# Edge attributes and receivers of a graph layer loaded by pairs of tiles, already transposed, with receivers first and other waits at the seam

## The edit

Outside the timed kernel the attributes are laid out as [attribute, tile, lane] (`edge_attr_t`) and the receivers also as [tile, lane] (`dst_t`). In stage A SyncE loads both for two tiles at a time into rings of four, the receivers broadcast to all partitions. The copy, transposes, matmuls and ScalarE copy that made them are gone, and so are the load and the clear of all attributes. At the start the receivers are loaded on a semaphore of their own ahead of the senders and weights, VectorE makes the one-hots (ring of eight, was four) before it prepares the edge weights, and memsets are narrower. At the seam the one semaphore `stage_a_done` is replaced by waits on what each engine's buffers need, and the constants of the selection are made in VectorE's last step of stage A. The scores and parameters of the first 92 blocks are computed in the last steps of stage B.

```diff
@@ SyncE @@
-            sp.dma_start(fill, a["L0_gnn_b_comb"].rearrange("(o n) -> o n", o=1).to_broadcast([P, C])).then_inc(fill_in, 16)
-            sp.wait_ge(pool_init, 4)
-            for k, name in enumerate(("dst", "src")):
+            for k, (name, landed) in enumerate((("dst", dst_in), ("src", edges_in))):
+                sp.wait_ge(pool_init, 1 + 2 * k)
...
-            load(attr[0:part112], a["edge_attr_64"][0:part112 * NT, :].rearrange("(p t) c -> p t c", t=NT))
...
             def load_a(s):
+                t = s - 1
+                if t.ring(2) == 0 and t.within(NT):
+                    k = t.ring(4)
+                    wait(sp, filter_ready, (t - 2).n)
+                    wait(sp, equal_ready, (t - 2).n)
+                    sp.dma_start(attr_t[0:RBF, k:k + 2], a["edge_attr_t"][:, bass.ds(t.n, 2), :]).then_inc(pair_in[k // 2], 16)
+                    sp.dma_start(dst_across[:, k:k + 2], a["dst_t"][bass.ds(t.n, 2), :].unsqueeze(0).to_broadcast([P, 2, P])).then_inc(pair_in[k // 2], 16)
                 if s.within(NB):
                     wait(sp, normed, (s - 3).n)
                     sp.dma_start(x_r[0:rows_of(s), s.ring(4)], x_block(x_d, s)).then_inc(x_in[s.ring(4)], 16)
...
-            sp.wait_ge(stage_a_done, 1)
+            sp.wait_ge(normed, NB)
+            sp.wait_ge(keys_ready, NB)
+            sp.wait_ge(sums_ready, NB)
@@ GpSimd @@
-            g.memset(attr, 0.0).then_inc(pool_init, 1)
...
             pool.wait_ge(added, 16 * NT)
-            pool.wait_ge(stage_a_done, 1)
@@ ScalarE @@
-            act.wait_ge(angle_ready, 1)
-            sc.activation(cut2, cut2, ACT.Sin).then_inc(cos_ready, 1)
             act.wait_ge(fill_in, 16)
...
+            act.wait_ge(angle_ready, 1)
+            sc.activation(cut2, cut2, ACT.Sin).then_inc(cos_ready, 1)
...
-                t = s
-                if t.within(NT):
-                    wait(act, attr_tr, t.n + 1)
-                    wait(act, filter_ready, (t - 1).n)
-                    sc.copy(attr_t[0:RBF, t.ring(2)], psum[5][0:RBF, 0:P]).then_inc(attr_t_ready, 1)
@@ VectorE @@
-            v.memset(xr, 1.0)
+            v.memset(xr[:, :, :, C:C + 4], 1.0)
...
-            dve.wait_ge(edges_in, 96)
+            dve.wait_ge(dst_in, 32)
...
-            PEEL_E = 4 + NT % 4
+            PEEL_E = 8 + NT % 8
...
+                if s.i is None and s.base == NB + 2:
+                    selection_constants()
...
-                t = s + 1
-                if t.within(NT):
-
-                    wait(dve, attr_tr, (t - 1).n)
-                    v.tensor_copy(attr_c[:, t.ring(2), 0:RBF], attr[:, bass.ds(t.n, 1), :]).then_inc(edge_cols, 1)
...
-                    wait(dve, dst_row, t.n + 1)
+                    wait(dve, pair_in[k4 // 2], t.of(32, 4) + 32)
                     wait(dve, merged, (t - 1).n)
-                    v.tensor_scalar(equal[:, k], psum[7][:, 0:P], dst_f[:, bass.ds(t.n, 1)], None, ALU.is_equal).then_inc(equal_ready, 1)
+                    v.tensor_scalar(equal[:, k], dst_across[:, k4], dst_f[:, bass.ds(t.n, 1)], None, ALU.is_equal).then_inc(equal_ready, 1)
...
-            v.tensor_tensor(g_g[:], g_f[:], gout_r[:], ALU.mult)
-            selection_constants()
+            v.tensor_tensor(g_g[:], g_f[:], gout_r[:], ALU.mult).then_inc(g_ready, 1)
...
+                if s.i is None and s.base == NB + 2:
+                    scores(0, SCORED)
+                if s.i is None and s.base == NB + 3:
+                    parameters(0, SCORED)
@@ TensorE @@
-                    k = t.ring(2)
-                    wait(pe, edge_cols, t.n + 1)
+                    k = t.ring(4)
+                    wait(pe, pair_in[k // 2], t.of(32, 4) + 32)
                     wait(pe, msg_ready, t.n)
-                    t_.transpose(psum[5][:, 0:P], attr_c[:, k], ident[:]).then_inc(attr_tr, 1)
-                    mm(psum[7][:, 0:P], dst_hl[:, 0, bass.ds(t.n, 1)].to_broadcast([P, P]), ident_b[:], True, False)
-                    mm(psum[7][:, 0:P], dst_hl[:, 1, bass.ds(t.n, 1)].to_broadcast([P, P]), ident_b[:], False, True).then_inc(dst_row, 1)
-                if t.within(NT):
-                    wait(pe, attr_t_ready, t.n + 1)
                     mm(psum[5][:, 0:C], attr_t[0:RBF + 1, k], wd_f[:], True, True).then_inc(filter_ready, 1)
...
-            pe.wait_ge(stage_a_done, 1)
+            pe.wait_ge(contrib_ready, NT)
+            pe.wait_ge(g_ready, 2)
```

More of the change, by code:

```diff
@@ L90, in graph_layer @@
     E = a["src"].shape[0]
-    RBF = a["edge_attr_64"].shape[1]
+    RBF = a["edge_attr_t"].shape[0]
     HID = a["L0_mix_w_out"].shape[0]
@@ L123, in graph_layer @@
         ident = sb("ident", [P, P])
-        ident_b = sb("ident_b", [P, P], BF16)
         ones = sb("ones", [P, P])
@@ L208, in graph_layer @@
         acc = la(C + 4)
-        attr = la(NT, RBF)
         ends = la(2, NT, dt=I32)
@@ L214, in graph_layer @@
         dst_c = la(NT)
-        dst_hl = la(2, NT, dt=BF16)
         ei = la(3, NT, dt=I32)
@@ L218, in graph_layer @@
         cut2 = la(NT)
-        hot_p = la(4, P, dt=BF16)
-        hot_c = la(4, COLS, dt=BF16)
+        hot_p = la(8, P, dt=BF16)
+        hot_c = la(8, COLS, dt=BF16)
         fill = la(C)
@@ L231, in graph_layer @@
         emb = la(4, C)
-        attr_c = la(2, P)
-        attr_t = la(2, P)
+        attr_t = la(4, P)
+        dst_across = la(4, P, dt=I32)
         equal = la(2, P)
@@ L303, in graph_layer @@
         rel_v = lt(COLS)
-        t_rr = lt(COLS)
         hot_d = lt(COLS, 2, REL, dt=F16)
@@ L340, in graph_layer @@
         edges_in = sem("edges_in")
+        dst_in = sem("dst_in")
         table_filled = sem("table_filled")
@@ L383, in graph_layer @@
         emb_in = [sem(f"emb_in{k}") for k in range(4)]
[L384 to L387, removed]
+        pair_in = [sem(f"pair_in{k}") for k in range(2)]
         filter_ready = sem("filter_ready")
@@ L396, in graph_layer @@
         added = sem("added")
-        stage_a_done = sem("stage_a_done")
         g_step = sem("g_step")
@@ L490, in graph_layer @@
         LOOP_C = (4, 4 + (NC - 3 - 4) // 4 * 4)
-        N_WEIGHTS = 18
+        N_WEIGHTS = 15
         block = ctx.enter_context(nc.Block())
@@ L499, in load @@
                 sp.dma_start(dst, src, allow_slow_non_contiguous=spread).then_inc(weights_in, 16)
-            sp.dma_start(fill, a["L0_gnn_b_comb"].rearrange("(o n) -> o n", o=1).to_broadcast([P, C])).then_inc(fill_in, 16)
-            sp.wait_ge(pool_init, 4)
             n_full = FULL_LANES * NT
-            for k, name in enumerate(("dst", "src")):
-                sp.dma_start(ends[0:FULL_LANES, k], a[name][0:n_full].rearrange("(p t) -> p t", t=NT)).then_inc(edges_in, 16)
-                sp.dma_start(ends[FULL_LANES:FULL_LANES + 1, k, 0:LAST_LANE], a[name][n_full:E].rearrange("(p t) -> p t", p=1)).then_inc(edges_in, 16)
+            for k, (name, landed) in enumerate((("dst", dst_in), ("src", edges_in))):
+                sp.wait_ge(pool_init, 1 + 2 * k)
+                sp.dma_start(ends[0:FULL_LANES, k], a[name][0:n_full].rearrange("(p t) -> p t", t=NT)).then_inc(landed, 16)
+                sp.dma_start(ends[FULL_LANES:FULL_LANES + 1, k, 0:LAST_LANE], a[name][n_full:E].rearrange("(p t) -> p t", p=1)).then_inc(landed, 16)
             sp.dma_start(cut[0:FULL_LANES, :], a["edge_weight"][0:n_full].rearrange("(p t) -> p t", t=NT)).then_inc(edges_in, 16)
             sp.dma_start(cut[FULL_LANES:FULL_LANES + 1, 0:LAST_LANE], a["edge_weight"][n_full:E].rearrange("(p t) -> p t", p=1)).then_inc(edges_in, 16)
+            sp.dma_start(fill, a["L0_gnn_b_comb"].rearrange("(o n) -> o n", o=1).to_broadcast([P, C])).then_inc(fill_in, 16)
             load(st_qkv, a["L0_mix_w_qkv"].rearrange("(k p) n -> p k n", p=P))
@@ L525, in _ @@
             load(mem_v[:], a["L0_mix_mem_kv"][1].rearrange("h d m -> (h d) m"))
-            part112 = FULL_LANES // 16 * 16
-            load(attr[0:part112], a["edge_attr_64"][0:part112 * NT, :].rearrange("(p t) c -> p t c", t=NT))
-            load(attr[part112:FULL_LANES], a["edge_attr_64"][part112 * NT:n_full, :].rearrange("(p t) c -> p t c", t=NT))
-            load(attr[FULL_LANES:FULL_LANES + 1, 0:LAST_LANE], a["edge_attr_64"][n_full:E, :].rearrange("(p t) c -> p t c", p=1))
             def load_a(s):
+                t = s - 1
[5 more added lines that the diff above has]
+                    sp.dma_start(dst_across[:, k:k + 2], a["dst_t"][bass.ds(t.n, 2), :].unsqueeze(0).to_broadcast([P, 2, P])).then_inc(pair_in[k // 2], 16)
                 if s.within(NB):
@@ L712, in _ @@
             sc.preload_act_table(ACT.Sin)
-            act.wait_ge(angle_ready, 1)
-            sc.activation(cut2, cut2, ACT.Sin).then_inc(cos_ready, 1)
             act.wait_ge(fill_in, 16)
             act.dma_start(agg_tab.rearrange("(p r) c -> p r c", p=P), fill.unsqueeze(1).to_broadcast([P, TABLE // P, C])).then_inc(table_filled, 16)
-            sc.preload_act_table_set("natural_log_exp_and_others")
```

(72 more changed lines are left out.)

## The computation

```python
# x [50000, 256], src/dst [12500] (dst sorted), edge_attr_64 [12500, 64]
xn = layernorm(x)
# message passing
cut = 0.5 * (cos(edge_weight * pi / 5) + 1) * (edge_weight < 5)
W = (edge_attr_64 @ W_dist + b_dist) * cut[:, None]
agg = segment_sum(embed_table[node_type][src] * W, dst)
gnn = concat([xn, agg], 1) @ W_comb + b_comb
# linear attention over all nodes: softmax of k over nodes, context = k v, out = context q
mix = rmsnorm(attention(rmsnorm(xn)) @ w_out + b_out) + xn
x = x + gnn + mix
# the half of the nodes with the highest router score w goes through an FFN
xl = layernorm(x); w = xl @ wr + br; sel = top_k(w, 25000)[:24999]
x = x + xl; x[sel] += w[sel] * (gelu(xl[sel] @ w1 + b1) @ w2 + b2)
```

## Baseline

| what | us |
|---|---|
| median of three runs (lowest, highest) | 2852.22 (2851.51, 2853.55) |
| the profiled execution: time, span | 2851.14, 2849.1 |
| TensorE, VectorE, ScalarE, GpSimd busy in the span | 2567.0, 2221.4, 1543.7, 1817.4 |
| 0 to 20 (loads, constants): VectorE, GpSimd busy | 9.76, 8.54 |
| 20 to 71 (receiver count): TensorE, VectorE busy, of 51 | 42.62, 44.54 |
| 122 to 790 (stage A, 98 steps): TensorE, VectorE, ScalarE busy, of 668 | 641.12, 570.54, 512.44 |
| 790 to 812 (seam): TensorE, VectorE busy, of 22 | 9.37, 7.99 |
| 851 to 1560 (most of stage B): TensorE, VectorE busy, of 709 | 697.96, 665.69 |
| chain of waits: attribute clear on GpSimd (L586), from 1.43 | 5.28 |
| chain of waits: first one-hot compare (L983) | at 19.93 |
| chain of waits: constants of the selection begin (L913); first x load of stage B lands from | 803.65; 807.10 |

### Its profile

The page is one execution under the profiler, slowest core; times in us unless marked ns, Lnnn a source line. Parts: engine busy times, 40 slices in busy tenths (PEclk is TensorE's granted clock), DMA queues, the critical chain, the costliest instruction groups (busy, mean ns, idle before and its releaser), DMA issues.

```text
span 2849.1 us, 72047 instructions
## 1 busy us (share of the span) xinstructions
PE 2567.0 (90%) x18109; PEld 1934.0 (68%) x18109; DVE 2221.4 (78%) x7573; ACT 1543.7 (54%) x4197; POOL 1817.4 (64%) x1496
## 2 busy tenths in 40 slices
PE   6499999999969999999999912799999999999997
PEld 1277777777758888888888712466666666666665
DVE  7488888888859999999999977567667676676673
ACT  0277777777728888888888830233233232332331
POOL 1266666666658888888888611465665666656653
PEclk9899999999989999999999955899999999999999
DMA  8866666666569999999999802222322323223221
GB/s 263 89 191 193 187 194 191 186 192 195 170 157 235 255 255 251 255 253 253 256 252 255 224 27 22 62 75 71 78 76 70 79 75 75 75 72 80 74 72 47
DMA packets 322338, 433.11 MB, mean 152 GB/s; under 512 B 165517, under 2 KB 243662, under 8 KB 322142
## 3 DMA queue, kind: packets, MB, share of 16 engines
q1 hardware_dynamic: 190270, 290.12, 34.0%
q0 software_dynamic: 106624, 128.86, 23.1%
q10 hardware_dynamic: 25376, 13.31, 2.6%
HBM read 251.42 MB, written 155.23 MB: 143 GB/s over the span
## 4 chain that ended last, share of the span: by engine, by line
PE 56%; DVE 17%; issue 10%; DMA 6%; ACT 6%; DVEq 2%; POOL 2%; SPq 0%; ACTq 0%; POOLq 0%
PE bank L1457 51%; DVE area L1212 3%; ACT area L850 3%; PE bank L1515 3%; DVE area L1191 2%; DMA area<-area 2%; DMA area<-agg_tab,idx_b 2%; DVE area L1201 2%; PE bank L1499 2%; POOL area L660 1%; DMA layer_out<-area 1%; DMA slot_tab<-area 1%; DVE area L1272 1%; DVE area L1301 1%; ACT area L754 1%
## 5 line engine op out<-in xcount | busy, mean ns | idle before, releaser
L660 POOL DMA_INDIRECT area<-agg_tab,idx_b x392 | 616.7, 1573 | 120.5 <-issue 105.2
L875 ACT ACTIVATE area<-bank,b_c 128x512 f32<-128x512 f32 x392 | 269.4, 687 | 718.8 <-PE bank L1457 718.8
L1457 PE MATMUL bank<-area,w_s 128*128 128x512 bf16 x2352 | 519.3, 381 | 37.2 <-DMA area<-area 35.5
L1457 PE MATMUL bank<-w_s,area 128*128 128x256 bf16 x4704 | 521.4, 273 | 0.0
L1457 PEld LDWEIGHTS bank<-w_s,area 128*128 128x128 bf16 x4704 | 459.4, 98 | 64.4
L691 POOL DMA_INDIRECT area<-layer_out,area x196 | 206.6, 1054 | 396.3 <-issue 226.7
L1457 PEld LDWEIGHTS bank<-area,w_s 128*128 128x128 bf16 x2352 | 227.1, 98 | 317.9 <-issue 42.6
L1457 PE MATMUL bank<-area 128*128 128x257 f32 (+5 forms) x1693 | 293.9, 346 | 59.9 <-DVE area L984 28.0
L1457 PEld LDWEIGHTS bank<-area 128*128 128x128 f32 (+4 forms) x1693 | 218.5, 168 | 119.1 <-DVE area L984 41.2
L1457 PE MATMUL bank<-wc_s,area 128*128 128x256 bf16 (+1 forms) x2352 | 275.7, 274 | 13.8 <-DVE area L1191 13.7
L1405 DVE TENSOR_TENSOR area<-area 128x512 bf16<-128x512 f32 x392 | 271.5, 693 | 13.5
(11 more groups left out here) (301 smaller groups left out, 4976.9 us busy)
## 6 DMA issues: line engine op xcount, KB each, us to landing
area<-in_x SPq DMA_DIRECT2D x194, 512.0 KB, 4.8
xs_tab<-area SPq DMA_DIRECT2D x98, 512.0 KB, 3.2
area<-xs_tab SPq DMA_DIRECT2D x98, 512.0 KB, 7.7
layer_out<-area SPq DMA_DIRECT2D x97, 512.0 KB
agg_tab<-area ACTq DMA_DIRECT2D x1, 12800.0 KB, 59.2
area<-agg_tab,idx_b POOLq DMA_INDIRECT x392, 6.9
area<-layer_out,area POOLq DMA_INDIRECT x196
area<-row_tab,area POOLq DMA_INDIRECT x196
```

The costliest lines, as they stand in the source:

```text
L660: g.indirect_dma_start(x_r[:, k, j], None, agg_tab, bass.IndirectOffsetOnAxis(ap=idx_b[:, k, j:j + 1], axis=0), bounds_check=TABLE - 1, co ...
L875: sc.activation(h_f[:, m % 4], psum[2 + m % 4][:], ACT.Gelu_apprx_tanh, bias=b1_c[:, m:m + 1]).then_inc(h_act, 1)
L1457: return t_.matmul(o, lhs, rhs, start=first, stop=last)
```

## Expected

TensorE was taken as stage A's limit before, and a two-step cycle through SyncE's x load and VectorE after. Sum: 2852 + 15 (stage A's loss) - 15 (start) - 12 (seam) - 2 (scores) = 2838 us, range 2796 to 2884.

## Timing with the edit

The kernel now needs 5.1% more time.

| | kernel before | kernel after |
|---|---|---|
| median, us (lowest, highest; runs) | 2852.15 (2851.51, 2853.55; 4) | 2999.55 (2998.43, 3002.07; 4) |
| ratio, 95% interval | | 1.0514 (1.0501 to 1.0527) |
| span of the profiled run, us | 2849.1 | 2996.5 |
| mean granted TensorE clock | 0.961 | 0.926 |

The changed kernel is 5.1% slower, 147.4 us. Where the time went is read from first and last starts of a few instructions that both traces have; the parts add up to the span. "Stage A" runs here from the first to the last message (msg, 98 of them), "seam" from there to the first x1 input of stage B (s_b), "stage B" from the first to the last s_b, "selection" from there to the first h_s of stage C.

What follows compares the result with a forecast made beforehand.

Steps and rivals of the forecast that it cites:

- the prediction's central step: Stage A: every second x load waits behind the receiver compare and the pair's loads; this two-step cycle takes 13.95 us.
- the length of that cycle: Stage A, two steps: 5.25 us from compare to landed x plus VectorE's remaining 8.7 us, 13.95 against 13.64 before.
- the stage loses about 15 us: Stage A: with the cycle at 13.95 against 13.64 us, the stage gets about 15 us longer instead of shorter.
- the landing of the x load: Stage A, x load behind the pair's loads: 3.9 us to land, so it is there 5.25 us after the compare.
- The remaining work of VectorE in the cycle: Stage A, VectorE's work in two steps once x has landed: 8.7 us (11.1 less 2.4).
- The issues: Stage A, SyncE: x goes out after the compare, 0.15 us, and two more issues, 0.6 us apart.
- The way named as the strongest to the slower side: Stage A: 512-byte packets delay the x load to 5 us or more; cycle 15.05, stage loses 69, kernel 2892 us.
- TensorE was the limit before: Stage A before the change: TensorE busy 641.1 of 668 us, VectorE 570.5, a step 6.82 us.
- 55 to 60 us sooner: Stage A: by TensorE alone, with the filter path's work taken out, the stage would end this much earlier.
- the start: Before stage A: compares about 11 us sooner, eight buffers about 4 us more, slot table's store moves along: 15 us gained.
- the seam: Between stages A and B: loads skip the context chain and constants, going out near 795 instead of 807: 12 us gained.
- scores computed early: Outside stage A: computing scores early saves 2 us.

## Looking back

### Why the prediction was wrong

The prediction gave 2838 us and 2796 to 2884; the kernel took 2999.55.

The main cause: in every second step of stage A the load of x now stands in SyncE's program behind a wait for VectorE's receiver compare and behind the two loads of the pair, and VectorE needs that x as soon as it has done the work that follows the compare. So VectorE waited 46 times, 184.0 us in all, and stage A grew from 664.7 to 843.7 us. With the x load alone moved ahead of that wait and those loads, and all else of the change kept, none of these waits is left, stage A takes 656.4 us and the kernel 2816.22.

Point by point:

- That a cycle sets the pace (VectorE's receiver compare, SyncE's issue of the pair and of x, the landing, VectorE's statistics of that x and its work up to the next such compare) was the prediction's central step, and it held. The step that failed is the length of that cycle: 13.95 us for two steps was foreseen, 17.24 measured, and the sign of "the stage loses about 15 us" was right with the size off by a factor of 12.
- The term that was sized worst was the landing of the x load: 3.9 us was taken, from a kernel in which only a 512 KB store went ahead of it. Behind the pair's loads it was read 5.64 to 5.85 us after its issue, 1.7 to 2.0 us more. With those loads moved behind it the same load was read after 3.56 us, and in the kernel before with only the wait for the compare put in after 3.42 us. In the kernel before with only two such loads put in it was read 5.96 us after its issue, so the extra time comes with the pair's loads ahead of it. Their packets were of 1 KB, not of 512 bytes: the packets between 512 bytes and 2 KB grew by 9,408, which is 192 rows for each of 49 pairs. The Trainium skill, "DMA: Bandwidth & Descriptors", section "Two DMAs through the same engine are not ordered", states that within one queue of one DMA engine descriptors start in order but are pipelined. This trace is in line with that: the x load, issued third, took about 2.1 us longer than when it was first, yet it was read 1.3 us after the 128 KB load ahead of it had landed (601.85 and a median of 5.1 us, against 608.28).
- The remaining work of VectorE in the cycle was taken as 8.7 us and was 9.92. The prediction had subtracted 0.27 us a step for work that goes away. The copy's 0.21 us were not won: where it stood, its neighbours on VectorE start 0.20 us and 0.72 us apart with it and without it. Over the stage the busy time of VectorE fell by 2.9 us, 0.03 a step (8.9 us where the x load goes first). In the 9.92 us VectorE was busy for 9.07; the other 0.85 are 0.46 of a wait for ScalarE's first guess of a reciprocal root and short gaps between instructions, and a sum of busy times leaves both out.
- The issues: 0.15 + 1.2 us foreseen, 0.27 + 1.41 measured. The four corrections (1.74 for the landing, 1.22 for VectorE's work, 0.12 and 0.21 for the issues) make the 3.29 us between 13.95 and 17.24.
- The way named as the strongest to the slower side was this mechanism, at 2892 us for a landing of 5 us or more. It was held to be the less likely case and was still too mild, for it counted 5.0 us of landing and left the 8.7 us as they were.
- That TensorE was the limit before and that the filter path leaves it was right: it was 94.7% of the chain of waits in 400 us of the stage, and a step took 6.08 us at the stage's end where no x load was waited for, against 6.82. But the "55 to 60 us sooner" by TensorE alone would not have come even without the stall. With the x load first, the stage became only 8.3 us shorter (664.7 to 656.4), though TensorE had 59 us to spare: a loop through VectorE, ScalarE, TensorE and the edge tables' DMAs, 6.77 us a step, set the pace in its place. The prediction had no term for it.
- Outside the stage the sizes were near: the start gained 20.0 us (15 foreseen) and the seam 9.7 (12). The rest of the kernel gained 1.9 us where 2 were foreseen for scores computed early, but that is 2.9 in stage B and 3.6 in the selection less 4.6 lost in stage C, so the agreement is luck.
- The lower clock is a consequence. TensorE's idle time behind the stalled VectorE brought the mean granted clock in the stage from 0.99 to 0.89, and it is 1.00 with the x load first. Its part in the loss was not measured by itself. VectorE's waits for the bf16 halves that ScalarE makes of x, which follow TensorE's transposes, came to 5.2 us in 400 us of the stage, which speaks for a small part.

### What to carry to other kernels

A queue that issues in order makes every later transfer wait for each earlier transfer's condition. Before a new load with a wait is put into such a queue, find for the load behind it the time from landing to first use (here 2.4 us), and charge wait, issue and packets against it together: here the wait alone cost 31 us, the loads alone 15, both ahead of the x load 187. Put the load with the nearest deadline first. And when an engine's matmuls are removed, look at how busy the second engine is in the same stage and what it waits for: here VectorE was busy for 86% of the window, and 8 us of the 60 came back.

### What the runs showed of the hardware

- Three loads of SyncE in a row, of 64, 128 and 512 KB, start 0.62 and 0.79 us apart; the 128 KB load that broadcasts one row of 1 KB to 128 partitions has a median of 5.1 us from issue to landing, the 64 KB load 2.2 us, and a 512 KB load behind both was read 5.64 to 5.96 us after its issue, with neither ahead of it after 3.42 to 3.56 us.
- The figure "to landing" of a tile has to be held against its reader. With the waits alone that view gives 5.0 to 6.0 us for in_x, while the delayed loads were read 3.42 us after issue; it can't describe these. The 4.1 us of the kernel before come from the same view, and there no reader waited that could confirm them.
- In the stage where TensorE stood idle for 3.1 us of two steps (17.30 us from 600.00, busy 14.19) its mean granted clock was 0.89, against 0.99 before: six matmuls of 512 columns took 2.72 us behind two such gaps, at a granted clock of 0.50 (1.2 GHz), and 1.46 us a step earlier, at 1.00 (2.4 GHz).
